# Building the place tables of a fused attention and mixture-of-experts kernel: block and place tables with one small matmul per batch in place of 78 full-row comparisons

**Trace summary.** The page is one execution under the profiler, slowest core; times in us unless marked ns, Lnnn a source line. Parts: engine busy times, 40 slices in busy tenths (PEclk is TensorE's granted clock), DMA queues, the critical chain, the costliest instruction groups (busy, mean ns, idle before and its releaser), DMA issues. The chain is left out here.

```text
span 2051.7 us, 31341 instructions
## 1 busy us (share of the span) xinstructions
PE 2001.8 (98%) x9703; PEld 1633.8 (80%) x9703; DVE 1589.7 (77%) x3222; ACT 951.9 (46%) x1609; POOL 975.7 (48%) x905
## 2 busy tenths in 40 slices
PE   5999999999999999999999999999999999999998
PEld 3888888788888888888777877778787787877887
DVE  7788788688888888888878677786777867778673
ACT  3556565455555555555534343343433434344341
POOL 2145555455555555555644443544435345354442
PEclk8999999999999999999999999999999999999999
DMA  4456644588888888888643333233222232232311
GB/s 150 143 186 212 240 151 136 175 268 266 266 271 276 272 268 265 271 270 277 203 142 100 113 103 93 87 102 108 101 92 93 96 112 97 97 103 86 108 47 67
DMA packets 177199, 334.15 MB, mean 163 GB/s; under 512 B 26480, under 2 KB 61300, under 8 KB 177079
## 3 DMA queue, kind: packets, MB, share of 16 engines
q1 hardware_dynamic: 140428, 231.03, 35.2%
q0 software_dynamic: 33600, 99.92, 14.8%
q10 hardware_dynamic: 3051, 1.73, 0.3%
HBM read 224.20 MB, written 119.05 MB: 167 GB/s over the span
## 5 line engine op out<-in xcount | busy, mean ns | idle before, releaser
L648 PE MATMUL ps_o<-w_hi,xt_hi 128*128 128x512 f32 x1024 | 425.8, 416 | 0.0
L650 PE MATMUL ps_o<-w_hi,xt_lo 128*128 128x512 f32 x1024 | 403.5, 394 | 0.0
L649 PE MATMUL ps_o<-w_lo,xt_hi 128*128 128x512 f32 x1024 | 400.1, 391 | 0.0
L1718 PE MATMUL bank<-t,a_hi 128*128 128x512 f32 x896 | 359.5, 401 | 13.5 <-DVE h L1870 7.4
L1719 PE MATMUL bank<-t,a_hi 128*128 128x512 f32 x896 | 353.0, 394 | 0.0
L1720 PE MATMUL bank<-t,a_lo 128*128 128x512 f32 x896 | 352.6, 393 | 0.0
L803 ACT ACTIVATE xt_hi<-ps_t 128x512 fp32r<-128x512 f32 x256 | 152.1, 594 | 360.2 <-PE ps_t L622 360.2
L988 DVE SCALAR_TENSOR_TENSOR x<-ps_o,gate,x_in 128x512 f32<-128x512 f32 x256 | 191.7, 749 | 110.7 <-PE ps_o L650 79.3
L562 POOL DMA_INDIRECT rows<-pool_dram,plug_rows x188 | 205.1, 1091 | 54.1 <-issue 50.6
L650 PEld LDWEIGHTS ps_o<-w_hi,xt_lo 128*128 128x128 f32 x1024 | 193.1, 189 | 45.0
L1718 PEld LDWEIGHTS bank<-t,a_hi 128*128 128x128 f32 x896 | 168.8, 188 | 70.5 <-DVE h L1870 16.6
(11 more groups left out here) (174 smaller groups left out, 3723.7 us busy)
## 6 DMA issues: line engine op xcount, KB each, us to landing
x_in<-in_x SPq DMA_DIRECT2D x64, 1024.0 KB
out_x<-x SPq DMA_DIRECT2D x63, 1024.0 KB, 5.2
c_in<-in_ctx SPq DMA_DIRECT2D x64, 308.0 KB
o_raw<-in_W_out SPq DMA_DIRECT2D x64, 256.0 KB, 3.0
tok<-tokens_dram SPq DMA_DIRECT2D x60, 256.0 KB, 2.8
weights<-in_W SPq DMA_DIRECT2D x16, 512.0 KB, 3.5
weights<-in_V SPq DMA_DIRECT2D x16, 512.0 KB, 4.6
wv_raw<-in_W SPq DMA_DIRECT2D x16, 512.0 KB, 3.6
```

The lines of the kernel that those rows point to most:

```text
L648: eng.matmul(ps_o[j][:], xt_hi[j][:, own], w_hi[:, c, :], start=c == 0, stop=False)
L649: eng.matmul(ps_o[j][:], xt_hi[j][:, own], w_lo[:, c, :], start=False, stop=False)
L650: mm = eng.matmul(ps_o[j][:], xt_lo[j][:, own], w_hi[:, c, :], start=False, stop=last and c == KC - 1)
L1718: eng.matmul(out, s_hi, m_hi, start=first, stop=False, skip_group_check=True)
```

**Timings so far.**

| | us |
|---|---|
| time, median of three runs (2049.49 to 2049.99) | 2049.86 |
| the profiled execution's own time | 2053.49 |
| its span in the trace | 2051.7 |
| TensorE busy with matmuls | 2001.8 (98%) |
| VectorE busy | 1589.7 (77%) |
| ScalarE busy | 951.9 (46%) |
| GpSimd busy | 975.7 (48%) |
| start of the first `project` matmul | 40.53 |
| start of the first matmul with the one-hot matrix | 48.44 |

**Task.**

```python
# x: 64 batches x 512 positions x 512 features; ctx: 64 x 77 x 1024; lens: 64 x 77 integers
def rmsnorm(x, g): return x * rsqrt(mean(x * x, -1) + 1e-5) * g

def first_layer(embeds, patch_embeds, patch_lens, W_in, b_in, g_res, g_init):
    h = einsum('bld,ed->ble', rmsnorm(embeds, g_res), W_in) + b_in
    h_patch = rmsnorm(patch_embeds, g_init)[..., :512]
    bidx = cumsum(patch_lens, 1) - 1                 # where each patch ends; may lie past the row
    boundary = zeros((64, 512)).at[batch, bidx].set(1)
    depool = scan(h_patch)                           # a decaying sum over the 77 patches
    plug = clip(cumsum(boundary, 1) - 1, 0, 76)      # which patch each position takes
    return depool[batch, plug] + h

x = x + tanh(g_xattn) * first_layer(layernorm(x), ctx, lens, ...)
x = x + tanh(g_ffn) * mixture_of_experts(layernorm(x), 8 experts, top 2, ...)
```

**Modification.** The end of a patch is taken apart into a block of 16 positions (32 of them) and a place within it. Both parts are turned so that the patches lie on the partitions; one comparison makes the place table of all batches, four make the block tables, and for each batch one matmul of 77 x 32 by 77 x 16 counts the ends. The counts then lie with the blocks on 32 partitions and all 64 batches along the row, and one scan of 1024 columns runs over all of them; two small matmuls give each block what came before it and take off what the scan carried over from earlier batches. The table is stored to DRAM in runs of 16 numbers and partly read back for a later step (`plug_back`). Beside this the weight is loaded under a semaphore of its own and scaled and split as soon as it is there; the loads of the batches 1 to 3 and of the table's rows stand in another order; the first `depool` with its split moves behind the first `project`.

```diff
-        lens_i = sb("lens_i", [P, PATCHES], I32)
...
-        early = sb("early", [P, MARKS * SEQ // 4])
-        is_end = [early[:, i * SEQ // 4:(i + 1) * SEQ // 4].bitcast(F16) for i in range(MARKS)]
...
+        early = sb("early", [P, 2 * D])
...
+        in_block = x1[3][0:PATCHES, 0:2, :].rearrange("p t d -> p (t d)").bitcast(F16).rearrange("p (b h) -> p b h", h=BLOCKS)
+        in_span = x1[3][0:PATCHES, 2, :].bitcast(F16).rearrange("p (b l) -> p b l", l=SPAN)
+        marks = x1[3][0:BLOCKS, 3, :].bitcast(F16)
+        ended = x1[2][0:BLOCKS, 0:2, :].rearrange("p t d -> p (t d)")
+        plugs = x1[2][0:BLOCKS, 2, :].bitcast(F16)
...
         LOADS = [
-            (w_raw, io["w_in"].rearrange("(c p) e -> p c e", p=P)), (gain_res, io["gain_res"]),
-            (eye, io["c_eye"]), (decay, io["c_decay"]), (rank, io["c_rank"]), (carry, io["c_carry"]),
+            (above, io["c_above"]), (eye16, io["c_eye16"]), (decay, io["c_decay"]), (rank, io["c_rank"]),
             (gain_ctx, io["gain_ctx"][0:D].partition_broadcast(PATCHES)),
...
@@ -388,23 +396,26 @@
                 eng.dma_start(p_in[k][:], plug_dram[b].partition_broadcast(PATCHES)).then_inc(plug_loaded[k], DMA)
 
             halves = plug_dram.rearrange("b (h s) -> h b s", h=2)
-            for h in range(2):
-                eng.dma_start(lens_i[h * BATCH:(h + 1) * BATCH, :], io["lens"]).then_inc(marks_loaded, DMA)
-            eng.dma_start(pos[:], io["c_pos"]).then_inc(marks_loaded, DMA)
-            eng.dma_start(eye16[:], io["c_eye16"]).then_inc(marks_loaded, DMA)
+            blocks = plug_dram.rearrange("b (h l) -> h b l", l=SPAN)
+            eng.dma_start(lens_i[:], io["lens"]).then_inc(marks_loaded, DMA)
+            eng.dma_start(eye[:], io["c_eye"]).then_inc(marks_loaded, DMA)
+            eng.dma_start(steps[:], io["c_steps"]).then_inc(marks_loaded, DMA)
             load(0, 0)
             eng.wait_ge(const_set, 4)
             for i in range(2):
                 eng.dma_start(patch[i][PATCHES:ROWS, :], io["b_in"]).then_inc(const_loaded, DMA)
-            eng.wait_ge(const_loaded, CONSTS)
+            eng.wait_ge(batch_loaded[0], 2 * DMA)
+            load(1, 1)
+            eng.wait_ge(plug_ready, 1)
+            eng.dma_start(blocks, plugs.rearrange("h (b l) -> h b l", l=SPAN)).then_inc(plug_stored, DMA)
+            eng.wait_ge(plug_stored, DMA)
+            load_plug(0, 0)
+            for k in range(2, GROUP):
+                load(k, k)
             for k in range(1, GROUP):
-                load(k, k)
-            eng.wait_ge(plug_ready, 1)
+                load_plug(k, k)
             for h in range(2):
-                eng.dma_start(halves[h], plug[h * BATCH:(h + 1) * BATCH, :]).then_inc(plug_stored, DMA)
-            eng.wait_ge(plug_stored, 2 * DMA)
-            for k in range(GROUP):
-                load_plug(k, k)
+                eng.dma_start(plug[h * BATCH:(h + 1) * BATCH, :], halves[h]).then_inc(plug_back, DMA)
...
+            def lo_weight(c):
+                eng.wait_ge(w_hi_ready, c + 1)
+                eng.tensor_tensor(w_lo[:, c, :], w_raw[:, c, :], w_hi[:, c, :].bitcast(F32), ALU.subtract).then_inc(w_lo_ready, 1)
+
+            for c in range(KC - 1):
+                lo_weight(c)
             eng.wait_ge(const_set, 4)
             root(0, 0)
-            for c in range(KC):
-                eng.wait_ge(w_hi_ready, c + 1)
-                eng.tensor_tensor(w_lo[:, c, :], w_raw[:, c, :], w_hi[:, c, :].bitcast(F32), ALU.subtract).then_inc(w_lo_ready, 1)
+            lo_weight(KC - 1)
             lo_patch(0, 0)
             root(1, 1)
...
@@ -657,12 +672,10 @@
                 j = t % 2
                 if isinstance(n, int) and n == 0:
                     project(0, 0, lambda: None)
+                    eng.wait_ge(decay_hi_ready, 1)
+                    eng.wait_ge(decay_lo_ready, 1)
+                    depool(0, 0)
                     project(1, 1, between)
-                    eng.wait_ge(plug_ready, 1)
-                    for h in range(2):
-                        mm = eng.matmul(ps_turned[:, h * P:(h + 1) * P], plug[:, h * P:(h + 1) * P], eye16[:],
-                                        start=True, stop=True, skip_group_check=True)
-                    mm.then_inc(plug_turned, 1)
                 elif not (isinstance(n, int) and n == 1):
                     project(n, t, between)
...
+                if isinstance(n, int) and n == 2:
+                    eng.wait_ge(plug_back, 2 * DMA)
+                    for h in range(2):
+                        mm = eng.matmul(ps_turned[:, h * P:(h + 1) * P], plug[:, h * P:(h + 1) * P], eye16[:],
+                                        start=True, stop=True, skip_group_check=True)
+                    mm.then_inc(plug_turned, 1)
...
-            def add_marks(p, i, first=False, last=False):
-
-                eng.wait_ge(marked, p + 1)
-                eng.matmul(ps_m[:, 0:SEQ // 2], eye16[:], is_end[i], start=first, stop=last,
-                           skip_group_check=True).then_inc(mark_added, 1)
-
-            for p in range(MARKS):
-                add_marks(p, p, first=p == 0)
-            with eng.Fori(1, ROWS // MARKS - 1) as m:
-                for i in range(MARKS):
-                    add_marks(MARKS * m + i, i)
+            eng.wait_ge(marks_loaded, 3 * DMA)
+            for i in range(2):
+                eng.wait_ge(parts_ready, i + 1)
+                mm = eng.transpose(ps_parts[:, i, :], parts[:, i, :], eye[0:BATCH, 0:BATCH])
+                mm.then_inc(parts_turned, 1)
+            eng.wait_ge(span_ready, 1)
+            for i in range(2):
+                for b in range(i * BATCH // 2, (i + 1) * BATCH // 2):
+                    if b % (BATCH // 4) == 0:
+                        eng.wait_ge(marked, b // (BATCH // 4) + 1)
+                    own = slice(b % (BATCH // 2) * SPAN, (b % (BATCH // 2) + 1) * SPAN)
+                    mm = eng.matmul(ps_o[i][0:BLOCKS, own], in_block[:, b, :], in_span[:, b, :], start=True, stop=True, skip_group_check=True)
+                mm.then_inc(mark_added, 1)
+
+            eng.wait_ge(const_loaded, CONSTS)
+            eng.wait_ge(ended_ready, 1)
+            at_end = ended.rearrange("p (b l) -> p b l", l=SPAN)[:, :, SPAN - 1]
+            eng.matmul(ps_past, above[:, 0, :], at_end, start=True, stop=False, skip_group_check=True)
+            eng.matmul(ps_past[:, 1:], above[:, 1, :], at_end[:, 0:BATCH - 1], start=False, stop=True,
+                       skip_group_check=True).then_inc(past_ready, 1)
             turn_tile(0, 0)
-            for i in range(MARKS):
-                add_marks(ROWS - MARKS + i, i, last=i == MARKS - 1)
-            eng.wait_ge(decay_hi_ready, 1)
-            eng.wait_ge(decay_lo_ready, 1)
-            depool(0, 0)
-
-            eng.wait_ge(ended_ready, 1)
-            eng.matmul(ps_c[:, 0:1], carry[:], ended[:, SEQ // 2 - 1:], start=True, stop=True).then_inc(carried, 1)
...
+            eng.dma_start(w_raw, io["w_in"].rearrange("(c p) e -> p c e", p=P)).then_inc(weight_loaded, DMA)
+            eng.dma_start(gain_res[:], io["gain_res"]).then_inc(weight_loaded, DMA)
             for dst, src in LOADS:
                 eng.dma_start(dst[:], src).then_inc(const_loaded, DMA)
...
+            eng.wait_ge(weight_loaded, 2 * DMA)
+            for c in range(KC):
+                eng.activation(w_raw[:, c, :], w_raw[:, c, :], ACT.Copy, scale=gain_res[:, c:c + 1]).then_inc(w_scaled, 1)
+                eng.wait_ge(w_scaled, c + 1)
+                eng.activation(w_hi[:, c, :], w_raw[:, c, :], ACT.Copy).then_inc(w_hi_ready, 1)
             square_row(0, 1, 0)
             eng.wait_ge(const_loaded, CONSTS)
             eng.activation(gate[:], gate_in[:], ACT.Tanh).then_inc(gate_ready, 1)
             eng.activation(ffn_gate[:], ffn_gate_in[:], ACT.Tanh).then_inc(gate_ready, 1)
             eng.activation(decay_hi[:], decay[:], ACT.Copy).then_inc(decay_hi_ready, 1)
 
-            for c in range(KC):
-                eng.activation(w_raw[:, c, :], w_raw[:, c, :], ACT.Copy, scale=gain_res[:, c:c + 1]).then_inc(w_scaled, 1)
-            for c in range(KC):
-                eng.wait_ge(w_scaled, c + 1)
-                eng.activation(w_hi[:, c, :], w_raw[:, c, :], ACT.Copy).then_inc(w_hi_ready, 1)
             norm_tile(0, 0, 0, 0)
             norm_tile(1, 0, 0, 1)
             hi_patch(0, 0)
-            hi_pool(0, 0)
             hi_tile(0, 0)
             square_row(1, 1, 1)
...
+                        if isinstance(n, int) and n == 0:
+                            hi_pool(0, 0)
...
+            eng.tensor_tensor(ends[:], ends[:], wraps[:], ALU.add).then_inc(prep, 1)
+            eng.wait_ge(prep, 4)
+            eng.tensor_scalar(wraps[:], ends[:], 1.0 / SPAN, 0.5 / SPAN - 0.5, ALU.mult, ALU.add).then_inc(prep, 1)
+            eng.wait_ge(prep, 5)
+            eng.tensor_scalar(wraps[:], wraps[:], NEAREST, None, ALU.add).then_inc(prep, 1)
+            eng.wait_ge(prep, 6)
```

(84 more changed lines are left out.)

**Effect.** The edit hardly moved the run time (-0.13%).

| | before | after |
|---|---|---|
| time, median of 22 runs each, us | 2050.41 | 2047.91 |
| lowest and highest | 2047.57 to 2052.75 | 2045.94 to 2053.08 |
| profiled execution's own time | 2053.49 | 2047.91 |

The ratio is 0.9987, with a 95% interval of 0.9981 to 0.9993: the change gains 2.5 us by the medians, 1.4 to 3.9 us by the interval, and stays within 0.2%. The two traces differ by 5.6 us in span (2051.7 and 2046.1), but the profiled execution of before lay 3.1 us above its own median, so they are compared stage by stage.

A forecast was written before the change was run, and what follows sets the result against it. TensorE is busy for 98% of the span, so only an earlier start of its steady work can gain: first projection 10 us earlier, 4.5 us given back, 5.5 us left, so 2044.3 us, between 2040.8 and 2048.2 us.

The forecast's parts named there:

- The new steps on VectorE: At the kernel's start: small steps, turn, comparisons, last matmuls, clip and scan, from about 8.5 us to near 20.5 us.
- the first batch's statistics: At the start on VectorE, behind the scan: to begin near 20.5 us, 3 us later than the 17.31 us before.
- The normalised tile: At the start: 7.0 us from the first batch's statistics to this tile, as in the kernel before.
- the projection: First projection on TensorE: to start near 30.5 us, 10 us earlier, with turn, split and first matmul adding about 3 us.
- The path from the first projection to the first one-hot matmul: At the start: 12 to 12.5 us instead of 7.9, with the depool now in between, giving back 4.5 us.
- The danger that the forecast named: Table's store in short runs delays loads behind it by over 10 us: about 2055 us; chance 0.03 of over 0.2% slower.
- the claim that what the front keeps reaches the end: From the start to the kernel's end: the 5.5 us left of the earlier start come off the whole time.

**Why the prediction was right in its range and wrong in its size.**

The forecast was 2044.3 us, 5.5 us under the time before, with two chances in three for a gain of over 0.2%. Measured were 2047.91 us and a gain of 2.5 us (1.4 to 3.9), inside the range of 2040.8 to 2048.2 but less than half of the gain, and within 0.2%.

- **The main cause of the gain is the table in place of the 78 comparisons.** They held VectorE for 17.7 us, and the first projection on TensorE stood behind the last of them. With block and place tables it came at 26.61 us instead of 40.53. With the new tables, but the weight scaled and split as late as before, it came at 26.25 us and the kernel gained 2.4 us (0.6 to 4.3); with the old comparisons and the weight scaled and split early it stayed at 40.58 us and nothing was gained.
- **The front, step by step.** The new steps on VectorE were put at 12 us, from 8.5 to 20.5 us; they started at 6.96 us, and the first batch's statistics followed at 17.30 us, at the time they had before (17.31), not 3 us later. The normalised tile came 5.9 us behind the statistics, where 7.0 were forecast. So the projection came 13.9 us earlier instead of 10. The path from the first projection to the first one-hot matmul was forecast at 12 to 12.5 us and took 12.6; it gave back 4.7 us, close to the 4.5 forecast, by a 4.1 us wait of TensorE. The danger that the forecast named, a store of the table in short runs that holds up the loads behind it by over 10 us, did not come: the store landed in 3.0 us, and no wait of TensorE names it.
- **A term was missing behind that wait.** The granted clock was 0.50 from 40 to 48 us (before the change 0.50 from 40 to 44 and 0.84 from 44 to 48), and of 9.2 us won at the one-hot 5.6 were left when VectorE added the ninth tile (74.05 us instead of 79.66). With the second batch's statistics ahead of the depool's low half the wait was gone, the clock stayed at 1.00, the ninth tile came 5.9 us earlier, and the kernel was 9.7 us faster than before by the medians (6.6 to 12.1). So wait and clock together took back more than the changed kernel kept; of the 5.9 us 3.6 were there at the one-hot, and the rest came behind it.
- **The 5.6 us of the front matched the forecast by two errors that cancel**, 3.9 us too little ahead of the projection and 3.8 us too little given back behind it, and that is luck. It is also not a fixed number: a second trace of the old front, in a kernel that differed only in code that never runs, had the ninth tile 1.9 us earlier, as the clock was low for a shorter time (0.57 instead of 0.50 from 40 to 44 us, and 1.00 instead of 0.84 from 44 to 48). Taken over two traces of either front the gain is 3.7 to 6.3 us.
- **The step that failed was the claim that what the front keeps reaches the end.** In the expert loop, 1000 us later and not touched by the change, VectorE's code was now fetched anew in every pass, five packets of 8 KB, and TensorE waited for VectorE once more in each. VectorE's jump back took 2.78 to 2.85 us instead of 0.28 to 0.31. The first six passes took 764.4 us instead of 762.7, so 1.7 us of the gain were lost there. Putting 101 unexecuted instructions back ahead of the loop removed the fetches, brought the jump to 0.29 to 0.34 us and the six passes to 762.9 us, with the kernel 4.4 us faster than before (2.5 to 6.2); 27 unexecuted instructions in the old kernel brought the fetches in, the jump to 2.78 to 2.97 us and the six passes to 765.6 us, and cost 7.0 us in all. That the length of VectorE's program, by where it puts the loop, causes the fetches is shown both ways; which blocks have to be held together for the loop to stay in place was not tried.
- **The account.** As an estimate, 3.7 to 6.3 us from the front less 1.7 us in the loop leaves 2.0 to 4.6 us, which overlaps the measured 1.4 to 3.9. It is not closed. In the two traces taken by themselves the spans differ by 5.6 us, as the front does, although the loop takes 1.7 us back: between the ninth tile and the loop the trace before lost 1.6 us more than the trace after, and it has a fall of the clock there that the other lacks (0.66 between 365 and 370 us). That execution of the kernel before took 3.1 us more than its median. So 1.7 us of the missing 3.0 are shown to lie in the loop; for the rest, how often the clock falls in ordinary executions at the front and behind it, the runs give no number.
- The Trainium skill's "Runtime: NRT & Kernel Launch", section "Instruction fetch mechanics", says that a taken branch to code outside the small window that an engine holds must wait for a fetch of that code. The rows agree: two of the five packets of a pass moved between 1405 and 1412 us, around the jump back to the start of the loop at 1406.61 us, which took 2.8 us. The section gives blocks of 16 KiB; the packets here are 8 KB (0.69 MB in 84), and the measurement decides.

**What to carry to other kernels.**

A stage at the start is worth what the next wait behind it leaves: follow the chain to the first stretch of steady work, and move independent work of the freed engine into its new idle time, here worth 5.9 us at the ninth tile. An edit that changes an engine's instruction count moves every later loop of that engine: count the instruction fetches per pass before and after, and try a padding that is not executed before crediting or blaming the edit. Where the profiled execution lies above its median, compare stages, not spans.

**What the runs showed of the hardware.**

- Code placement alone moved this kernel by 7.0 us (4.5 to 9.4): 27 instructions that never run. Of it 2.8 us fell in the first six passes of the loop; VectorE also stood still for 5.9 us where its program passes over the branch that is not taken, which cost some 3 us by the tiles before and behind it. That this, too, is a fetch was not tried by itself.
- 64 matmuls of 77 x 32 by 77 x 16 kept TensorE busy for 2.3 us in all at a granted clock of 1.00, hidden for the most part under the comparisons that feed them. VectorE's scan took 2.86 ns for a column of 1024 (2932 ns), the comparison 1.2 ns (1220 ns).
- A jump back of VectorE took 0.28 to 0.34 us where no code was fetched and 2.78 to 2.97 us where it was. In the loop over the experts the kernel lost only about 0.3 us of that per jump (1.5 to 1.7 us in six passes with five jumps).
- Beside each of three subtractions of GpSimd (128 x 512, 1.32 to 1.40 us) one comparison of VectorE (128 x 256) took 1.36 to 1.37 us, against a median of 0.28; 39 comparisons took 10.98 us instead of 7.73.
- A store of 64 KB in runs of 16 numbers (32 bytes) landed in 3.0 us, against 1.9 us for either half-table in runs of 512 bytes, and no wait of TensorE names it.
